# One projection product per image row, output bands added in memory by transfers, and new call orders

## Chip, cores and metric

One core of one Trainium2 chip. The metric is the device time of one execution of the whole program in microseconds (us), the median over runs. The engines are TensorE (PE; PEld is its weight load), VectorE (DVE), ScalarE (ACT), GpSimd (POOL) and the queue of SyncE (SP).

## The reference, cut to what matters

The input is 32 images of 128 channels and 56 x 56 pixels, float32. Four layers follow one another, each `x + something(x)` or a masked `x`:

```
L0  flat maximum per channel -> drop box of 5 x 5 around it; channel gate from
    sigmoid(w2 relu(w1 mean(x))), the 38 highest channels are masked and rescaled
L1  p = w_in x (16 maps);  fs = fft2(p);  mag = mean_m |fs|
    energy[bin] over 90 angle bins, smoothed; two peaks -> gain(ky, kx)
    x = x + w_out ifft2(fs * gain).real
L2  the same with one peak and another gain
L3  x = x + dwconv3x3(x);  x = x + ffn(x)
    x = x + window attention(x)          # 7 x 7 windows, 4 heads, linear attention
    x = x + dwconv3x3(x)                 # here: tap_b
    x = x + ffn(x)                       # here: ffn_b_in, relu_b, ffn_b_out, ffn_add_b
```

L1 and L2 take their 16 maps from the same tensor in the kernel: the projection has three sets of 16 maps (the maps of L1, the change that L1 makes to the maps of L2, and the maps of L2), 48 in all.

## The kernel before

The program runs a loop over steps. In step i the attention half ("att") works on image i, the middle ("mid": the first depthwise convolution and the first FFN) on image i + 1, the front ("front": L0 to L2) on image i + 2, and the load with its maximum ("pre") on image i + 3. Five engines each hold one hand-written list of calls per step, `step_`, and run it in order; semaphores are the only tie between them. Steps 1 to 28 are alike.

Names and lines that matter here (lines as in the profile):

- `project` (L1671, PE): for each of the 56 image rows two products, each with 128 x 56 weights (the row's pixels) and 24 columns, one half of the 48 maps each, into the lower and the upper half of the partitions of one PSUM bank. `take_projection` (L491, ACT) copies 21 rows at a time to `proj_sb`.
- `rows_dft` (L1685, PE): per set of 16 maps, 8 products with 56 x 112 weights (two maps by 56 rows) and 58 columns; the two halves of the partitions go to two banks. Transform k waits for the copy of transform k - 1. `take_rows` (L497, ACT) copies; `columns_dft` (L1696 to L1699) follows.
- `power` (L1051), `weigh` (L1056), `fold`, `energies` (L1714), `peaks` (L1068 to L1115), `scale_spectra` (L1124): the frequency branch on DVE with TensorE and ACT between. `inverse` (L1722) and `inverse_rows` (L1730) go back; `spread_maps` on SP's queue takes the maps to memory and back in another layout (L394, L399); `expand` (L1741) and `expand_add` (L1137, DVE) add them to the image.
- `maximum` (L979) and `where_maximum` (L983), DVE, over the whole plane of 3136 pixels.
- `tap_b` (L1249, DVE): 8 taps for each of 4 chunks of 14 rows, in place in `x6`, which shares memory with `yz`. Tap n belongs to chunk n // 8; its last tap raises `x6_ready`.
- `ffn_b_in` (L1874), `relu_b` (L638), `ffn_b_out` (L1884): the second FFN over 8 bands of 7 rows (392 pixels). `ffn_add_b` (L1260, DVE) adds the product to `x6` and raises `out_ready`. `store` (L443, GpSimd's queue) writes a chunk, two bands, to the output.
- `cubes_and_residual` (L437, GpSimd): cubes of the keys, 8 per image, in the same queue as `store` and behind it.
- `add_position` (L1175), `query_cubes` (L1186), `take_y` (L1220), DVE; `project_keys` (L1774), `project_queries` (L1784), `query_statistics` (L1803), `keys_values` (L1818), `attend` (L1830), PE; `take_queries` (L554), `query_squares` (L581), `key_squares` (L574), ACT: parts of the attention that the new lists move.

A float32 product leaves two records in the trace, so the counts of TensorE's rows are twice the calls'.

## Time and profile before

| | |
|---|---|
| median of 3 runs | 5093.27 us (5092.66 to 5100.4) |
| the profiled execution, whole | 5108.89 us |
| its span, first to last instruction | 5106.8 us |
| PE busy | 4542.1 us (89%) |
| PEld busy | 3225.3 us (63%) |
| DVE busy | 4533.4 us (89%) |
| ACT busy | 3197.6 us (63%) |
| POOL busy | 677.7 us (13%) |

Busy time is the union of an engine's instructions; waits on semaphores are not in it. Products on PE are pipelined and their ends are modelled. Each wait is put down to the engine whose work came last before the waiting instruction. A busy share over the whole span is an average over parts of a step with different limits, so the rows further down are taken by step and by part of a step.

### The profile page before, as it was taken

To read this page: it belongs to the slowest core of one execution; us is meant where nothing else is said; L and a number is where in the kernel's file an instruction comes from. 1 tells how busy PE (TensorE), PEld (TensorE's weight loads), DVE (VectorE), ACT (ScalarE), POOL (GpSimd) and SP (SyncE) were. 2 spreads that over 40 slices of the span, in tenths; PEclk is the share of its full clock that TensorE was granted. 3 is DMA by queue.
4 is the path that set the end of the run, shared out by engine and by line. 5 is a ranking of instruction groups with operands and counts; after the bars stand their busy time and mean duration, and the time that the engine had idled before them with its cause. 6 is when DMAs were issued, how large, how long until landed. Compare 5 with 4: busy or idle time off the path is not lost.

```text
span 5106.8 us, 129587 instructions
## 1 busy us (share of the span) xinstructions
PE 4542.1 (89%) x50448; PEld 3225.3 (63%) x50448; DVE 4533.4 (89%) x9092; ACT 3197.6 (63%) x9735; POOL 677.7 (13%) x656
## 2 busy tenths in 40 slices
PE   4699999999999999999999989999989999988987
PEld 4466666666666666666666666666666666666655
DVE  4699999999999999999999999899999999999875
ACT  1266666566665566666577666566666667675555
POOL 1011111111111011111011111011111111111111
PEclk8799999999999999999999999999999999999998
DMA  1000011100011100010100010100011100101000
GB/s 58 20 21 27 20 33 33 33 21 27 20 33 33 33 16 32 21 33 33 33 17 31 20 33 33 33 16 32 21 33 33 33 24 24 33 21 33 20 14 14
DMA packets 83850, 140.19 MB, mean 27 GB/s; under 512 B 65953, under 2 KB 66579, under 8 KB 78995
## 3 DMA queue, kind: packets, MB, share of 16 engines
q1 hardware_dynamic: 73004, 80.52, 5.3%
q0 software_dynamic: 10240, 51.39, 2.5%
q8 instruction: 405, 6.64, 0.5%
q14 instruction: 201, 1.65, 0.1%
HBM read 67.64 MB, written 64.23 MB: 26 GB/s over the span
## 4 chain that ended last, share of the span: by engine, by line
PE 48%; DVE 32%; issue 7%; ACT 7%; DMA 3%; POOL 1%; SPq 1%; DVEq 0%; ACTq 0%; POOLq 0%
DVE yz L1249 8%; DVE work L1152 8%; PE FB L1762 5%; PE FB L1671 4%; PE FB L1754 4%; PE BM L1803 4%; PE QY L1861 3%; PE KV L1774 3%; PE KV L1844 2%; PE QY L1844 2%; PE FB L1714 2%; PE BM L1784 2%; PE FB L1741 2%; PE KV L1854 2%; DVE i L983 2%
## 5 line engine op out<-in xcount | busy, mean ns | idle before, releaser
L1152 DVE SCALAR_TENSOR_TENSOR work<-x2p,wts,work 128x784 f32<-128x784 f32 x1024 | 1081.2, 1061 | 9.5 <-ACT work L539 0.7
L1249 DVE SCALAR_TENSOR_TENSOR yz<-x5p,wts,yz 128x784 f32<-128x784 f32 x1024 | 1052.9, 1031 | 36.5 <-ACT yz L629 23.0
L437 POOL TENSOR_TENSOR k<-k 128x512 f32<-128x512 f32 x256 | 368.5, 1440 | 1752.7 <-ACT k L574 1431.0
L1884 PE MATMUL QY<-hid_b,wts 128*128 128x392 f32 x1024 | 389.3, 508 | 47.2 <-DVE x5p L1236 33.8
L443 POOL DMA_DIRECT2D out_dram<-yz x128 | 70.5, 551 | 2672.0 <-DVE yz L1260 2664.3
L1762 PE MATMUL FB<-hid_f,wts 128*128 128x392 f32 x1024 | 414.3, 529 | 6.5 <-DVE x4w L1166 3.0
L1754 PE MATMUL FB<-work,wts 128*128 128x392 f32 x1024 | 398.6, 512 | 12.5 <-DVE x2p L1137 9.8
L574 ACT ACTIVATE k<-k 128x128 f32<-128x128 f32 x1024 | 302.3, 301 | 141.8 <-DVE k L1179 135.0
L547 ACT ACTIVATE hid_f<-FB,b,wts 128x392 f32<-128x392 f32 x512 | 321.4, 677 | 83.3 <-PE FB L1754 75.0
L596 ACT ACTIVATE k<-k,kst 128x128 f32<-128x128 f32 x1024 | 327.3, 390 | 8.3
L1791 PE MATMUL KV<-wts,x4w 128*128 128x128 f32 x2048 | 296.8, 289 | 39.9 <-ACT vk L566 39.9
L1803 PEld LDWEIGHTS BM<-onecol,q 128*64 128x64 f32 x8192 | 266.9, 139 | 103.3 <-issue 53.3
L1774 PEld LDWEIGHTS KV<-wts,x4w 128*128 128x128 f32 x2048 | 265.0, 198 | 99.6 <-issue 83.1
L1884 PEld LDWEIGHTS QY<-hid_b,wts 128*128 128x128 f32 x1024 | 176.8, 190 | 225.8 <-ACT hid_b L638 81.5
L1791 PEld LDWEIGHTS KV<-wts,x4w 128*128 128x128 f32 x2048 | 259.9, 195 | 87.4 <-ACT vk L566 60.5
L1803 PE MATMUL BM<-onecol,q 128*64 128x1 f32 x8192 | 286.0, 199 | 31.9 <-ACT q L554 29.9
L638 ACT ACTIVATE hid_b<-KV,b,wts 128x392 f32<-128x392 f32 x256 | 171.0, 677 | 224.8 <-PE KV L1874 224.8
L1774 PE MATMUL KV<-wts,x4w 128*128 128x128 f32 x2048 | 299.9, 291 | 2.4 <-DVE k L1175 2.4
L586 ACT ACTIVATE k<-k 128x128 f32<-128x128 f32 x1024 | 300.1, 297 | 0.6 <-POOL k L437 0.6
L623 ACT ACTIVATE yT<-KV,wts 128x392 f32<-128x392 f32 x256 | 139.5, 584 | 253.4 <-PE KV L1854 250.0
L1818 PEld LDWEIGHTS QY<-vk,k 64*64 64x64 f32 x8192 | 147.1, 132 | 225.7 <-issue 221.8
L1818 PE MATMUL QY<-vk,k 64*64 64x66 f32 x8192 | 180.2, 224 | 106.6 <-DVE yz L1220 61.6
(239 smaller groups left out, 10221.1 us busy)
## 6 DMA issues: line engine op xcount, KB each, us to landing
img<-in_x_dram SPq DMA_DIRECT2D x32, 1568.0 KB, 6.8
out_dram<-yz POOLq DMA_DIRECT2D x128, 392.0 KB, 2.6
maps_dram<-xe_sb SPq DMA_DIRECT2D x128, 98.0 KB
scr<-maps_dram SPq DMA_DIRECT2D x256, 49.0 KB, 2.0
tabs<-in_tabs_dram SPq DMA_DIRECT2D x1, 1891.0 KB
wts<-in_wts_dram SPq DMA_DIRECT2D x1, 817.5 KB
img<-in_sel_dram SPq DMA_DIRECT2D x1, 306.2 KB
rows<-in_rows_dram SPq DMA_DIRECT2D x3, 64.0 KB
```

What stands on the lines that cost most here:

```text
L437: nc.gpsimd.tensor_tensor(k3[:, r % 2, :, :], k2[:, :, :], k1[:, :, :], ALU.mult).then_inc(k3_ready, 1)
L547: A(hid_f[:, j, :], F[j][:, 0:BPIX], ACT.Relu, scale=wat["f0_s1"][:, j:j + 1], bias=b1[:, j:j + 1]).then_inc(hf_ready, 1)
L596: last = A(k3[:, r % 2, p, :], k3[:, r % 2, p, :], ACT.Copy, scale=kst[:, 3, p:p + 1])
L1152: ins = V.scalar_tensor_tensor(d, x2v[:, c * CROW + dy:(c + 1) * CROW + dy, dx:dx + W], wat["dw0"][:, taps[k]:taps[k] + 1], d, ALU.mult, A ...
L1249: ins = V.scalar_tensor_tensor(d, x5v[:, c * CROW + dy:(c + 1) * CROW + dy, dx:dx + W], wat["dw1"][:, taps[k]:taps[k] + 1], d, ALU.mult, A ...
L1754: M(F[j][:, 0:BPIX], wat["f0w1"][:, j * C:(j + 1) * C], work[:, r * BPIX:(r + 1) * BPIX], start=True, stop=True).then_inc(hf_ps, 1)
L1762: ins = M(F[2][:, 0:BPIX], wat["f0w2"][:, j * C:(j + 1) * C], hid_f[:, j, :], start=(j == 0), stop=(j == 1))
L1774: ins = M(KV0[:, p * C:(p + 1) * C], x4w[:, w:w + 2, :].rearrange("p a b -> p (a b)"), wat["wkv"][:, 0:C], start=True, stop=True)
L1791: ins = M(KV1[:, p * C:(p + 1) * C], x4w[:, w:w + 2, :].rearrange("p a b -> p (a b)"), wat["wkv"][:, C:2 * C], start=True, stop=True)
L1803: ins = M(BM[e, at:at + 1], t[:, w, :], onecol[:, :], start=True, stop=True)
L1818: ins = M(kvq[d, w % 2, p, :], k3[e, r % 2, p, d], vk[e, r % 2, p, :, h, :], start=True, stop=True)
L1884: ins = M((BY, BQ)[r % 2][:, 0:BPIX], wat["f1w2"][:, j * C:(j + 1) * C], hid_b[:, r % 2, j, :], start=(j == 0), stop=(j == 1))
```

## The change

- `project` makes one product per image row, with 48 columns; even rows go to the lower half of the partitions, odd rows to the upper half. `take_projection` takes 20, 20 and 16 rows. `proj_sb` holds even rows on the lower and odd rows on the upper partitions.
- `rows_dft` makes 16 products per set with 56 x 64 weights; half t of the partitions goes to half t of the partitions of one bank, and sets alternate between two banks. Only transform 2 waits for a copy (that of transform 0). The tables of `columns_dft` are permuted to fit.
- `ffn_add_b` is gone. ACT copies each band to `ob_sb` (two halves); GpSimd's queue stores `x6` as soon as a chunk's taps are done, and a second transfer per band adds `ob_sb` to the output in memory.
- `take_y` waits for the four stores of the image before instead of `out_done`; `box` waits for older drops.
- `t_sb`, `mag_sb`, `dwcw` and `mixw` move into memory that other buffers use at other times.
- All four `step_` lists are reordered; the end of each is below. The two calls of the maximum change their place only: their functions are the same in both kernels, over the whole plane.

```diff
-PROW = 21
+PROW = 20
...
-        projw = sb("projw", [C, 2, 3, MP])
+        projw = sb("projw", [C, 3, NM])
...
-        proj_sb = sb("proj_sb", [SLOT + W, 3 * MP, H])
+        proj_sb = sb("proj_sb", [C, 3 * NM, 32])
+        ob_sb = sb("ob_sb", [C, 2, BPIX])
...
             def store(i, c):
-                pool.wait_ge(out_ready, i * NB + 2 * c + 2)
+                pool.wait_ge(x6_ready, i * NCH + c + 1)
                 pool.dma_start(y_d[i, :, c * CROW * W:(c + 1) * CROW * W],
-                               x6[:, c * CROW * W:(c + 1) * CROW * W]).then_inc(out_done, 16)
+                               x6[:, c * CROW * W:(c + 1) * CROW * W]).then_inc(x6_stored[c], 16)
+
+            def add_to_output(i, r):
+                pool.wait_ge(x6_stored[r // 2], (i + 1) * 16)
+                pool.wait_ge(out_ready, i * NB + r + 1)
+                pool.dma_start(y_d[i, :, r * BPIX:(r + 1) * BPIX], ob_sb[:, r % 2, :], accum_op=ALU.add).then_inc(out_done[r % 2], 16)
 
             def step_(i):
                 for r in range(NB):
                     cubes_and_residual(i, r)
+                store(i, 0)
                 for c in range(NCH):
-                    store(i, c)
+                    if c + 1 < NCH:
+                        store(i, c + 1)
+                    add_to_output(i, 2 * c)
+                    add_to_output(i, 2 * c + 1)
...
+            def take_output(i, r):
+                act.wait_ge(ob_ps, i * NB + r + 1)
+                if r >= 2 or not first(i):
+                    act.wait_ge(out_done[r % 2], (i * (NB // 2) + r // 2) * 16)
+                A(ob_sb[:, r % 2, :], (BY, BQ)[r % 2][:, 0:BPIX], ACT.Copy).then_inc(out_ready, 1)
...
-                if c >= 2:
+                if c >= 2 or not first(i):
                     dve.wait_ge(x0_ready, i * NCH + c - 1)
...
-                    dve.wait_ge(out_done, i * 16 * NCH)
+                    for c in range(NCH):
+                        dve.wait_ge(x6_stored[c], i * 16)
...
-            def ffn_add_b(i, r):
-                dve.wait_ge(ob_ps, i * NB + r + 1)
-                dve.wait_ge(x6_ready, i * NCH + r // 2 + 1)
-                o = x6[:, r * BPIX:(r + 1) * BPIX]
-                V.tensor_tensor(o, (BY, BQ)[r % 2][:, 0:BPIX], o, ALU.add).then_inc(out_ready, 1)
...
-                    at = (h % PROW) * 3 * MP
+                    at, e = (h % PROW) // 2 * 3 * NM, (h % 2) * SLOT
...
-                    for g in range(2):
-                        ins = M(F[b][g * SLOT:g * SLOT + W, at:at + 3 * MP], x2v[:, 1 + h, 1:1 + W],
-                                projw[:, g, :, :].rearrange("p s m -> p (s m)"), start=True, stop=True)
+                    ins = M(F[b][e:e + W, at:at + 3 * NM], x2v[:, 1 + h, 1:1 + W],
+                            projw[:, :, :].rearrange("p s m -> p (s m)"), start=True, stop=True)
...
-                else:
-                    pe.wait_ge(q_ready, i * 3 + k)
-                for a in range(MP // 2):
+                if k == 2:
+                    pe.wait_ge(q_ready, i * 3 + 1)
+                for a in range(MP):
                     for t in range(2):
-                        ps_, at = slice(t * SLOT, t * SLOT + W), k * MP + 2 * a
-                        ins = M(F[t][0:R2, a * 2 * KX:(a + 1) * 2 * KX], proj_sb[ps_, at:at + 2, :].rearrange("p m h -> p (m h)"),
+                        ps_, at = slice(t * SLOT, t * SLOT + W), k * NM + 2 * a
+                        ins = M(F[k % 2][t * SLOT:(t + 1) * SLOT, a * 2 * KX:(a + 1) * 2 * KX], proj_sb[ps_, at:at + 2, :].rearrange("p m h -> p (m h)"),
                                 tab("dftw")[ps_, :], start=True, stop=True)
```

The end of a step and the start of the next in the lists, written as calls in order (k for keys and q for queries of the next image):

```
DVE before  peaks(1, 15..16) scale_spectra(1) tap_b 28..31 ffn_add_b 4..7 add_position(k0) relu_keys(k0)
            | expand_add 0..4 query_cubes(q0) add_position(k1) relu_keys(k1) key_reciprocals(k0) key_variance(k0) tap_f 0
DVE after   peaks(1, 16) scale_spectra(1) tap_b 28..31 add_position(k0) relu_keys(k0) query_cubes(q0)
            expand_add 0..3 add_position(k1) tap_f 0 relu_keys(k1) key_reciprocals(k0) key_variance(k0)
PE before   ffn_b_out 5 inverse(1) inverse_rows(1) ffn_b_in 6, 7 ffn_b_out 6, 7 project_keys(k0) expand 0..2 project_queries(q0)
PE after    ffn_b_out 5 inverse(1) inverse_rows(1) ffn_b_in 6, 7 project_keys(k0) ffn_b_out 6 project_queries(q0)
            ffn_b_out 7 expand 0..3 project_keys(k1) project_values(0) project_queries(q1)
ACT before  relu_b 5 take_transposed(1) take_inverse(1) relu_b 6, 7 key_squares(k0) take_queries(q0) query_squares(q0)
ACT after   relu_b 4 take_output 3, 4 relu_b 5 take_transposed(1) take_output 5 take_inverse(1) relu_b 6, 7 take_output 6
            take_queries(q0) query_squares(q0) key_squares(k0) take_output 7
```

## Rows read from the trace of the kernel before

**Rows 1.** The page's head: span and instruction count.

```profile
span 5106.8 us, 129587 instructions
```

**Rows 2.** Busy us and (x instructions) by stretch: steady middle, one step, part of attention.

```profile
192.40:4624.70 4432.30, 4035.26 (x45449) 2869.02 (x45448) 4057.41 (x8144) 2877.49 (x8796) 600.24 (x576) 0.98 0.09 28
2497.90:2648.70 150.80, 137.17 (x1570) 97.51 (x1569) 140.78 (x283) 99.73 (x304) 20.73 (x20) 1.00 0.09 28
2590.00:2620.00 30.00, 29.18 (x476) 20.98 (x474) 28.48 (x78) 29.21 (x108) 6.49 (x6) 1.00 0.01 3
```

**Rows 3.** Waits of DVE, 192.4 to 4624.7: for whom, us in total, times, longest.

```profile
DVE yz L1260 <- PE QY L1884: 115.1, 56, 3.4
...
DVE es L1068 <- PE FB L1714: 24.8, 30, 8.1
...
DVE wm L1056 <- ACT mag_sb L515: 13.6, 16, 2.6
```

**Rows 4.** Timeline of DVE, end of one step: start us, us, what, [idle before].

```profile
2690.19 0.64 DVE L1124 TENSOR_TENSOR spec<-spec,gain 112x464 f32<-112x464 f32 x1
2690.74 4.24 DVE L1249 SCALAR_TENSOR_TENSOR yz<-x5p,wts,yz 128x784 f32<-128x784 f32 x4
2694.90 1.03 DVE L1260 TENSOR_TENSOR yz<-QY,yz 128x392 f32<-128x392 f32 x2
2699.30 0.57 DVE L1260 TENSOR_TENSOR yz<-QY,yz 128x392 f32<-128x392 f32 x1 [3.36 <-PE QY L1884]
2700.61 0.57 DVE L1260 TENSOR_TENSOR yz<-QY,yz 128x392 f32<-128x392 f32 x1 [0.75 <-PE QY L1884]
2701.51 0.69 DVE L1175 TENSOR_TENSOR k<-KV,pos 128x512 f32<-128x512 f32 x1 [0.32 <-PE KV L1774]
...
2702.84 2.61 DVE L1137 TENSOR_TENSOR x2p<-FB,x2p 128x392 f32<-128x392 f32 x5
```

**Rows 5.** Timeline of PE, the same end of a step.

```profile
2690.88 1.77 PE L1722 MATMUL FB<-tabs,spec 112*116 112x224 f32 x8 [0.69 <-DVE spec L1124]
...
2695.04 1.58 PE L1874 MATMUL KV<-yz,wts 128*128 128x392 f32 x4
...
2700.41 1.05 PE L1774 MATMUL KV<-wts,x4w 128*128 128x128 f32 x8
2701.60 0.94 PE L1741 MATMUL FB<-scr,wout 32*128 32x392 f32 x6
2702.46 0.93 PE L1784 MATMUL BM<-x4w,wts 128*128 128x392 f32 x2
```

**Rows 6.** Groups by line and shape, whole run: x count | busy us, mean ns | idle before.

```profile
L1260 DVE TENSOR_TENSOR yz<-QY,yz 128x392 f32<-128x392 f32 x256 | 140.9, 561 | 143.8 <-PE QY L1884 143.8
L1186 DVE SCALAR_TENSOR_TENSOR q<-q,cols 128x392 f32<-128x392 f32 x256 | 164.6, 643 | 20.0 <-PE QY L1830 10.6 <-ACT q L581 9.1
L554 ACT ACTIVATE q<-BM 128x392 f32<-128x392 f32 x256 | 126.5, 494 | 56.2 <-PE BM L1784 52.0
L581 ACT ACTIVATE q<-q,cols 128x392 f32<-128x392 f32 x256 | 161.3, 630 | 2.9
```

**Rows 7.** Transfers: issue by GpSimd (ns min/median/max), landing of these stores, the image loads.

```profile
L443 POOL DMA_DIRECT2D out_dram<-yz x128: 539/539/710, 380.8 to 5102.5; - x128
...
DMA to landing us min/median/max: 2.6/2.6/4.1
...
img<-in_x_dram SPq DMA_DIRECT2D x32, 1568.0 KB, 6.8
```

**Rows 8.** Groups of PE by line and shape, whole run.

```profile
L1671 PE MATMUL FB<-projw,x2p 128*56 128x24 f32 x7168 | 200.7, 210 | 14.5 <-DVE x2p L1046 10.0 <-issue 4.5
L1685 PE MATMUL FB<-tabs,proj_sb 56*112 56x58 f32 x1536 | 97.7, 267 | 22.2 <-ACT hid_f L497 21.0 <-ACT proj_sb L491 1.1
L1803 PE MATMUL BM<-onecol,q 128*64 128x1 f32 x8192 | 286.0, 199 | 31.9 <-ACT q L554 29.9
L1830 PE MATMUL QY<-kbd,q 64*64 64x66 f32 x8192 | 183.1, 228 | 3.0
```

More of the change, by code:

```diff
@@ L704, in step_ @@
                 if att:
+                    key_sixths(i, 4)
                     take_kv(i, 3)
+                    take_queries(i, 5)
+                    spread_values(i, 4)
+                    take_values(i, 4)
+                    query_eps(i, 3)
+                    query_squares(i, 5)
                 if front:
@@ L790, in step_ @@
                 if att:
[L791 to L800 removed]
+                    take_output(i, 0)
                 if front:
@@ L1509, in step_ @@
                 if front:
-                    peaks(j, 0, 1)
+                    for s in range(5, 8):
+                        peaks(j, 0, s)
+                if att:
+                    tap_b(i, 13)
+                if front:
+                    peaks(j, 0, 8)
                 if att:
@@ L1522, in step_ @@
                 if front:
-                    peaks(j, 0, 7)
+                    for s in range(11, 14):
+                        peaks(j, 0, s)
+                if att:
+                    tap_b(i, 14)
+                if front:
+                    peaks(j, 0, 14)
                 if att:
@@ L1526, in step_ @@
                 if front:
-                    peaks(j, 0, 8)
-                if att:
-                    ffn_add_b(i, 0)
-                if front:
-                    for s in range(9, 11):
-                        peaks(j, 0, s)
+                    peaks(j, 0, 15)
                 if att:
@@ L1575, in step_ @@
                 if front:
-                    for s in range(8, 10):
+                    for s in range(4, 13):
                         peaks(j, 1, s)
@@ L1580, in step_ @@
                 if front:
[L1581 to L1586 removed]
+                    peaks(j, 1, 13)
                 if att:
@@ L2020, in step_ @@
                     rows_dft(j, 2)
+                if att:
+                    turn(i, 5)
+                if front:
                     columns_dft(j, 1)
+                    fold(j, 0)
+                    energies(j, 0)
                 if att:
```

548 lines of the change are left out of this document (272 added, 276 removed).

## The prediction

> **What bounds the kernel now.** I read the busy times by stretch first [rows 1, 2]. The kernel does the same work once per image; in the even middle part 29 steps take 4432.3 us, 152.8 us each, and the fastest steps take 150.8. In one such step VectorE (DVE) is busy 140.8 us, TensorE 137.2 and ScalarE 99.7. So two engines are nearly full, and DVE comes first: its 10.0 idle us are all that lies between its work and the period. ScalarE is far from full over the step, but not everywhere: in the third row of [rows 2], in the attention part, it is busy 29.21 of 30 us.
>
> Next the waits of DVE over those 29 steps [rows 3]. The largest by far is the wait of the adds that this change removes (L1260, `ffn_add_b`) for the product that they take: 115.1 us, 4.0 per step. Then come two waits on the frequency branch: the copy of the energies (L1068), 24.8, and the channel sum of the magnitudes (L1056), 13.6.
>
> Last I read the end of a step in order of time [rows 4, 5], since that is where the 4.0 us lie. DVE multiplies the second spectrum by its gain at 2690.19 (L1124), does four taps to 2694.98, and starts `expand_add` of the next image at 2702.84 (L1137). Call the end of the last tap T; the gap from T to `expand_add` is 7.86 us. In it DVE works on four adds and on the keys (1.03 + 0.57 + 0.57, then 0.69 and a relu of the same size, 3.55 in all) and waits the rest. Two chains run through this gap. One goes from the scaled spectrum over two inverse transforms (L1722 at 2690.88), the two map transfers and `expand` (L1741 at 2701.60). The other is TensorE's own: the last two bands from T on (L1874 at 2695.04), the next keys (L1774 at 2700.41), then `expand`. Both end at about the same time.
>
> **The bands that DVE no longer adds.** Eight adds of 0.561 us leave DVE per image [rows 6]: 4.49 us. Four stand ahead of L1124, among taps that never wait, so they come off the path whole: 2.24 us. The other four stand in the gap, and there something else is late next: with them gone DVE waits for `expand`, whose two chains the change does not shorten. The new TensorE order even puts `project_queries` (0.93, [rows 5]) ahead of `expand`, with `expand` then at about T + 7.2 instead of T + 6.6. I count the second four at nothing; if the gap closed with them, the price would be up to 2.25 of work and 4.0 of wait. One step moves into the gap: `query_cubes` of the next image (L1186, 0.643, [rows 6]), which came after `expand_add`: 0.64 us off. Gain of this part: 2.88.
>
> **What takes the adds' place.** ScalarE copies each band from PSUM: the nearest row is the take of the queries, 392 columns from PSUM, 494 ns [rows 6], so 8 x 0.494 = 4.0 us per image. They stand in the last third of the step, where ScalarE waits for products anyway, so they cost nothing there; only `take_output(7)` stands at the boundary. In exchange `take_queries` and `query_squares` of the next image now come ahead of `key_squares`, before `expand` is done. ScalarE sets the pace of the attention part [rows 2], so starting it earlier counts. I bound this between a loss of 0.5 (the copy alone) and a gain of 1.1 (0.494 + 0.630, the two that moved, [rows 6]), and take 0.5 gained.
>
> GpSimd's queue gets twelve transfers per image for four. `add_to_output` of bands 2c and 2c+1 is issued behind `store(c+1)`, so it waits for the taps of the next chunk, and behind all of them stand the next image's key cubes. The copy of band r+2 waits until the transfer of band r has landed, since `ob_sb` has two halves. Issue costs 0.54 us; the old store, 392 KB, lands 2.6 us after issue [rows 7]. The adding transfer carries half the bytes but must also read what it adds to; the trace shows no such transfer. I bound it between 2.6 and 5.2 (a read of that length, then the write) and take 3. Before the buffer is needed, TensorE has three band halves to do at 1.34 us (the last four took 2695.04 to 2700.41, [rows 5]): 4.0 us, less 1.1 for two issues, leaves 2.9 us in which a landing is hidden. So nothing at 3 us, and 2.3 us per step at 5.2. The cubes of the next image queue behind the last transfer, but need its key squares as well; those come at about T + 8.5, the last issue at T + 9.5, and the old trace started them no sooner, so nothing. The four waits of `take_y` on the stores and the reversed wait of `keys_values` lie many us after what they wait for: nothing.
>
> **The projection.** 112 products per image become 56 with twice the columns. The old ones are 224 records per image of 200.7/7168 = 28.0 ns each, 6.27 us [rows 8]. Does a record with 48 columns cost more than one with 24? A record with one column and 64 weight columns costs 286.0/8192 = 34.9 ns [rows 8], so at this size the moving columns do not set the price. 112 records cost 3.1 us at 28.0 ns, 3.9 at 34.9, and 6.27 if columns did count; I take 3.3, so 3.0 us off TensorE.
>
> **The row transforms.** 24 products become 48, on 64 x 64 corners. Old: 48 records per image of 97.7/1536 = 63.6 ns, 3.05 us. New: 96 records. Attention's product (L1830) uses all four corners of the array in turn and takes 22.4 ns per record [rows 8]; here only two corners alternate, so I take twice that, 44.7 ns, 4.29 us: 1.2 us more. The bounds are 2.15 us (four corners) and 8.6 (no two run together). The changed wait lets transforms 0 and 1 run without the copy between them.
>
> The trace has no two such products that share a PSUM bank from different halves of the array rows: `attend` and `keys_values` send each half to its own bank, as the old `rows_dft` did. The Trainium skill, TensorEngine Tiling (Array Packing), section Restrictions and Gotchas, says that different row tiles cannot access the same PSUM bank at once; the new `rows_dft` sends both halves to one bank. By that rule the 8.6 us would hold; no run here shows it yet, and it is a rival below.
>
> On balance the frequency branch is earlier by 3.0 - 1.2 = 1.8 us. DVE gains only what it waits for there: (24.8 + 13.6)/29 = 1.3 us per step [rows 3]. I take half, 0.65, since other steps around it are reordered too.
>
> **Nothing else.** `maximum` searched the whole plane before and the diff does not touch its two calls beyond their place, so that item of the change's title is worth nothing. `box` waits for drops that are its own past. The tables and buffers that share memory are ordered by the queues they stand in. The larger memset is once per run.
>
> **The sum.** 2.88 + 0.5 + 0.65 = 4.0 us per image, times 32 images 129 us. Against the profiled execution's span of 5106.8 [rows 1] that is 4978; that execution took 5108.9 in all, the median of the three runs is 5093.3, and I subtract from the median: 4964 us.
>
> **The rivals.** (a) *The gap closes too.* If the new orders have something for DVE to do from T to `expand_add`, the second four adds and their wait count as well: 2.25 + 4.0 more, at most 8.5 in a step with the first part; 5093 - 272 = 4821. Against it: both chains through the gap keep their length. (b) *The gap grows.* With `project_queries` ahead, `expand` 0.6 later and DVE with less to do, and nothing gained in the attention part: 2.88 - 0.6 - 0.5 = 1.8, 5036. For it: both chains end together in [rows 5]. (c) *Row transforms run one by one.* TensorE then has 8.6 - 3.05 - 3.0 = 2.6 us more than before in the stage in which DVE waits for the energies: 4.0 - 0.65 - 2.6 = 0.8 per step, 5068. The rule cited above speaks for it. (d) *Slower: the transfers land late.* The place is the copy of band 4, which stands ahead of `relu_b(5)` on ScalarE; from a landing of 2.9 us on, each us more delays the second inverse transform, the maps and `expand` one for one. From 6.9 us on the change is a loss; at 9 us the step is 2.1 us longer, 5160. The 1568 KB load lands in 6.8 us [rows 7], so 6.9 for 196 KB is far from every row of its size.
>
> **How the numbers follow.** Forecast, 2.5 to 6 us per step (4901 to 5013): 0.55. (a): 0.12. (b): 0.13. (c): 0.10, around 5068, so mostly still faster. (d) or new orders that cost more than they save: 0.10. A difference under 0.2% (10 us) can't be told from no change here. So faster 0.87, the same 0.04, slower 0.09. The range leaves out (d) and the far half of (a): 4870 to 5065.
>
> **What would show it.** Right: DVE's busy time per step falls by 4.4 us to about 136.4, its total waits hardly fall, and the largest is now `expand_add` waiting for `expand`, some 5 us per step. The projection's busy time halves; the row transforms' lies near 4.3 us per image (8 would be rival c). The transfers land in about 3 us, and the copies' idle time names TensorE and not a transfer (a transfer there is rival d). If the waits of DVE fall by 4 us as well, (a) holds. Wrong would be a period that doesn't move although DVE lost its 4.4 us: then TensorE's 137 us were the bound, or the attention part got longer by its new order.

## The result

```
                       median us   lowest to highest     profiled execution
before                 5092.97     5073.75 to 5108.48    span 5106.8
changed                5075.49     5062.43 to 5088.67    span 5086.8, in all 5088.67
changed / before       0.9967      0.9952 to 0.9981 (95%)
```

The change makes the kernel 17 us faster, 0.3%. I had forecast 4964, a gain of 129, and a range of 4870 to 5065 that the result misses by 10 us. The sign is right, the size is not, and the profile shows a loss that no step of the working has.

The page's head and the busy times of the changed kernel answer to [rows 1, 2]: the second line is the same stretch of 4432.3 us, the third one step, the others one boundary between two images. They start at 2670.25; T, the end of the last tap of `tap_b`, is 2670.32 there. Each line has the stretch, its length, the busy us and (x instructions) of PE, PEld, DVE, ACT and POOL in this order, then the granted clock of TensorE as a share of its full level, the busy share of the transfer engines and the GB/s that they moved.

```profile
span 5086.8 us, 126281 instructions
192.40:4624.70 4432.30, 4013.27 (x43660) 2862.32 (x43661) 3937.94 (x7953) 2962.64 (x9029) 782.83 (x801) 0.96 0.17 38
2627.30:2781.00 153.70, 140.98 (x1508) 100.75 (x1507) 136.06 (x275) 102.62 (x312) 26.89 (x28) 0.94 0.17 37
2670.25:2675.25 5.00, 5.00 (x21) 3.28 (x21) 1.08 (x3) 3.19 (x5) 2.33 (x3) 1.00 0.69 153
2675.25:2680.25 5.00, 3.15 (x13) 1.25 (x11) 1.31 (x3) 3.11 (x13) 0.86 (x1) 1.00 0.63 102
2680.25:2685.25 5.00, 4.69 (x17) 3.59 (x18) 2.88 (x6) 2.59 (x10) 2.64 (x3) 0.55 0.50 66
2685.25:2700.25 15.00, 14.02 (x151) 11.09 (x154) 13.75 (x23) 12.72 (x45) 2.18 (x3) 0.70 0.01 3
```

The same stretches of the kernel before, from its T at 2694.98 on:

```profile
2694.98:2699.98 5.00, 5.00 (x16) 2.96 (x16) 1.52 (x4) 3.20 (x5) 0.54 (x1) 1.00 0.47 141
2699.98:2704.98 5.00, 4.81 (x23) 2.44 (x22) 3.94 (x8) 1.93 (x10) 1.05 (x2) 1.00 0.28 100
2704.98:2709.98 5.00, 5.00 (x58) 3.75 (x58) 4.74 (x10) 5.00 (x22) 1.59 (x2) 1.00 0.01 3
2709.98:2724.98 15.00, 12.17 (x178) 8.89 (x177) 14.96 (x26) 14.87 (x51) 5.85 (x4) 1.00 0.01 2
```

VectorE's 140.8 busy us a step are now 136.06, as forecast, and the step did not get shorter: over the 4432.3 us VectorE works 119.5 us less than in [rows 2] and is idle for as much more, 4.1 us a step. From T + 5 to T + 10 TensorE works 3.15 us where it worked 4.81; in the next 5 us its granted clock is 0.55, and 0.70 in the 15 us after that, where it was 1.00. That is the half level, 1.2 GHz, for a part of each stretch.

To see how far one boundary stands for all, I cut 25 steps at the same instructions in both traces and took means (us, from the instructions' starts; "first" is the first of the next image's, `es` the copy of the energies):

```
from -> to                              before   changed
T -> first expand_add                     8.11      9.86
  -> first tap_f                          5.01      4.61
  -> first take_y                        14.34     15.95
  -> first window_conv_add (attention)   55.91     54.99
  -> first tap_b                         12.47     12.48
  -> es                                  20.89     16.64
  -> first scale_spectra                 10.17     12.28
  -> second scale_spectra                21.04     21.10
  -> T                                    4.80      4.80
period                                  152.75    152.71

mean granted clock at T + 10 to 15, 15 to 20, 20 to 30, 30 to 45:
before   0.98  0.98  0.97  0.93
changed  0.61  0.81  0.85  0.98
```

The stretch of the taps (first `tap_b` to T) wins 2.08 us, the attention part 0.92, and the boundary (T to `take_y`) loses 2.96: nothing is left. What the result wins (17 us, 20 between the two profiled executions) lies ahead of the third boundary and behind the 28th, where the pipeline fills and drains: T comes there 15 us earlier, and the drain is 4 us shorter.

The waits of VectorE in the same stretch as [rows 3]. The wait of `ffn_add_b` is gone with the adds; in its place stand the position add of the keys (L1213), the query cubes (L1224) and `expand_add` (L1175), all three at the boundary:

```profile
DVE k L1213 <- PE KV L1795: 149.0, 53, 6.7
DVE q L1224 <- ACT q L601: 83.3, 29, 5.0
DVE x2p L1175 <- PE FB L1762: 55.6, 68, 5.1
DVE es L1106 <- PE FB L1735: 42.9, 58, 5.7
```

The boundary in order of time, answering to [rows 4, 5]: the queues of GpSimd and SyncE, then the lines of ScalarE, VectorE and TensorE that wait:

```profile
2670.62 0.57 POOL L453 DMA_DIRECT2D out_dram<-yz  x1 [7.55 <-DVE yz L1288]
2671.18 1.78 POOL L459 DMA_DIRECT2D out_dram<-ob_sb  x2
...
2671.01 0.83 SPq L404 DMA_DIRECT2D maps_dram<-xe_sb  x2
2675.60 1.70 SPq L409 DMA_DIRECT2D scr<-maps_dram  x4
...
2677.05 0.50 ACT L665 ACTIVATE ob_sb<-QY 128x392 f32<-128x392 f32 x1 [3.06 <-DMA out_dram<-ob_sb]
...
2678.70 0.63 DVE L1224 SCALAR_TENSOR_TENSOR q<-q,cols 128x392 f32<-128x392 f32 x1 [3.08 <-ACT q L601]
2679.94 1.51 DVE L1175 TENSOR_TENSOR x2p<-FB,x2p 128x392 f32<-128x392 f32 x3 [0.61 <-PE FB L1762]
...
2675.99 1.48 PE L1905 MATMUL QY<-hid_b,wts 128*128 128x392 f32 x4
2678.98 0.93 PE L1762 MATMUL FB<-scr,wout 32*128 32x392 f32 x6 [1.52 <-DMA scr<-maps_dram]
```

In the kernel before:

```profile
2695.67 0.83 SPq L394 DMA_DIRECT2D maps_dram<-xe_sb  x2
2698.30 1.70 SPq L399 DMA_DIRECT2D scr<-maps_dram  x4
...
2696.23 0.54 POOL L443 DMA_DIRECT2D out_dram<-yz  x1 [9.10 <-DVE yz L1260]
```

In both, SyncE issues the write of the second layer's maps 0.7 us after T. Before, it can read them back 2.6 us after that; now 4.6 us. Beside the write there are now the store of the last quarter and the bands 4 and 5, all issued between T + 0.3 and T + 2.6; that these are the reason is tested below (e5b). `expand` needs the maps, so it comes late (1.52 us of idle TensorE, until the maps are read), and the clock falls.

ScalarE waits here as well: its copy of band 6 stands 3.06 us for a transfer, and the query cubes of VectorE come later by it. But VectorE is done with them at 2679.33 and waits 0.61 us more for `expand`; on the mean of the 25 boundaries below they end at T + 8.81, 1.1 us ahead of `expand_add`. So the maps set the time, with the copy next behind them.

The groups and transfers that answer to [rows 6 to 8]: projection, row transforms, the copies, and of the adding transfer the issue times and the landing.

```profile
L1692 PE MATMUL FB<-projw,x2p 128*56 128x48 f32 x3584 | 102.4, 218 | 11.9 <-DVE x2p L1084 11.9
L1706 PE MATMUL FB<-tabs,proj_sb 56*64 56x58 f32 x3072 | 104.9, 222 | 1.2 <-ACT proj_sb L511 1.2
L665 ACT ACTIVATE ob_sb<-QY 128x392 f32<-128x392 f32 x256 | 126.1, 492 | 297.3 <-DMA out_dram<-ob_sb 173.8 <-PE QY L1905 123.6
...
L459 POOL DMA_DIRECT2D out_dram<-ob_sb x256: 855/891/1254, 361.6 to 5078.3; - x128
...
DMA to landing us min/median/max: 3.5/4.0/7.9
```

### The profile page after: what moved, and what is told of

The parts are those of the page before. It is cut to its first block and busy times, and to the rows that moved or that the text cites. A ratio compares the mean times of both kernels' runs of the same rounds, so it can differ in the third digit from the quotient of the medians.

```text
span 5086.8 us, 126281 instructions
## 1 busy us (share of the span) xinstructions
PE 4494.2 (88%) x48400; PEld 3202.9 (63%) x48400; DVE 4386.4 (86%) x8836; ACT 3290.0 (65%) x9991; POOL 888.1 (17%) x913
## 5 line engine op out<-in xcount | busy, mean ns | idle before, releaser
L1190 DVE SCALAR_TENSOR_TENSOR work<-x2p,wts,work 128x784 f32<-128x784 f32 x1024 | 1052.3, 1033 | 11.1 <-ACT work L559 1.2
L1783 PE MATMUL FB<-hid_f,wts 128*128 128x392 f32 x1024 | 392.6, 506 | 10.0 <-DVE x4w L1204 6.0
L1812 PE MATMUL KV<-wts,x4w 128*128 128x128 f32 x2048 | 330.5, 311 | 32.4 <-ACT vk L586 32.4
L1795 PEld LDWEIGHTS KV<-wts,x4w 128*128 128x128 f32 x2048 | 293.4, 215 | 79.1 <-issue 61.9
L1812 PEld LDWEIGHTS KV<-wts,x4w 128*128 128x128 f32 x2048 | 289.9, 217 | 67.2 <-ACT vk L586 50.1
L1213 DVE TENSOR_TENSOR k<-KV,pos 128x512 f32<-128x512 f32 x256 | 174.2, 680 | 176.9 <-PE KV L1795 166.1
L1795 PE MATMUL KV<-wts,x4w 128*128 128x128 f32 x2048 | 319.0, 305 | 2.7 <-DVE k L1213 2.7
L665 ACT ACTIVATE ob_sb<-QY 128x392 f32<-128x392 f32 x256 | 126.1, 492 | 297.3 <-DMA out_dram<-ob_sb 173.8
L459 POOL DMA_DIRECT2D out_dram<-ob_sb x256 | 226.2, 928 | 508.1 <-ACT ob_sb L665 504.0
```

The source lines that it names most:

```text
L1190: ins = V.scalar_tensor_tensor(d, x2v[:, c * CROW + dy:(c + 1) * CROW + dy, dx:dx + W], wat["dw0"][:, taps[k]:taps[k] + 1], d, ALU.mult, A ...
L1783: ins = M(F[2][:, 0:BPIX], wat["f0w2"][:, j * C:(j + 1) * C], hid_f[:, j, :], start=(j == 0), stop=(j == 1))
L1795: ins = M(KV0[:, p * C:(p + 1) * C], x4w[:, w:w + 2, :].rearrange("p a b -> p (a b)"), wat["wkv"][:, 0:C], start=True, stop=True)
L1812: ins = M(KV1[:, p * C:(p + 1) * C], x4w[:, w:w + 2, :].rearrange("p a b -> p (a b)"), wat["wkv"][:, C:2 * C], start=True, stop=True)
```

## The experiments

Theories at the start: the transfers cost the boundary its time; the clock falls there for another reason; or the new orders of calls do it. Medians and ratios are against the kernel before, run beside each.

**The adding transfers taken out (e1).**

```diff
-                    add_to_output(i, 2 * c)
-                    add_to_output(i, 2 * c + 1)
...
-                if r >= 2 or not first(i):
-                    act.wait_ge(out_done[r % 2], (i * (NB // 2) + r // 2) * 16)
...
```

> The changed kernel without its eight adding transfers per image and without the waits for them; the second network's bands are still computed and copied, but never reach the output, so that work is left out. Transfer theory: the 17 to 18 us that the boundary between two images is longer by (2.95 us a step from the last spectra tap to the first take_y) come from these transfers, so about 32 x 2.95 = 94 us go and the kernel takes some 4980 us; the copy of band 6 no longer waits 3 us for a transfer, and the maps' transfer issues in 2.6 us again where it took 4.6. Clock theory: the products around the boundary are thinner than before whatever the transfers do, the granted clock falls there as now, and the time stays at 5060 to 5080 us. Order theory: the new order of ScalarE's calls alone costs the boundary its time; 5060 to 5080 us as well, with the clock of the boundary at 1.00.

5005.06 us, ratio 0.9813 (0.9795 to 0.983). 70 us of the loss hang on these transfers, or on ScalarE's wait for them, which goes with them (e2 and e4 tell the two apart). Period 150.20; the maps' read back starts at T + 4.44 (mean of 25) where the changed kernel has 5.24 and the kernel before 3.39: the store of the last quarter is still there, and now it is issued ahead of the maps' write (at T + 0.30, the write from T + 0.68 on). The kernel before has a store of the same size beside the write, that of the third quarter, but issues it after the write's start (T + 1.24); its last store comes at T + 6.49.

**The same transfers without the addition (e2).**

```diff
-... ob_sb[:, r % 2, :], accum_op=ALU.add).then_inc(out_done[r % 2], 16)
+... ob_sb[:, r % 2, :]).then_inc(out_done[r % 2], 16)
```

> The changed kernel with the same eight transfers per image, in the same places and of the same bytes, but written plainly over the output and not added to it, so the sum with the stored image is left out. If it is the adding that is slow (0.89 us to issue and 4.0 us to land against 0.54 and 2.7 of the plain stores), most of the 94 us go: 4985 to 5010 us. If it is the place in the queue (a band's transfer behind the next store, one channel for all), nothing goes: 5060 to 5080 us. Clock theory and order theory: 5060 to 5080 us.

5107.31 us, 1.0016 (1.0002 to 1.0031): slower than with the addition. Each plain transfer is cheaper, issued in 0.54 us and landed in 2.8 (with the addition 0.89 and 4.0), yet the read back starts at T + 5.61 and the first `expand_add` at 10.50. So it is not the price of adding, and what fits is that transfers of this size run in the same 3 us as the maps' write. Why the maps come later still beside the plain ones isn't settled: bands 4 and 5 are issued at T + 0.93 and 1.45 on the mean, with the addition at 0.90 and 1.46. This run also clears ScalarE's copies: they wait 10.7 us in all for a transfer, not 173.8, the next queries are copied at T + 5.93 and not 6.92, and the boundary is no shorter.

**The new projection alone in the kernel before (e3).** The products, row transforms and their copies of the changed kernel, with the old lists of calls.

```diff
-        projw = sb("projw", [C, 2, 3, MP])
+        projw = sb("projw", [C, 3, NM])
...
-        proj_sb = sb("proj_sb", [SLOT + W, 3 * MP, H])
+        proj_sb = sb("proj_sb", [C, 3 * NM, 32])
...
```

> The kernel before with the new projection alone: one product per image row, the row transforms by parity, the old lists of calls, the residual still added by VectorE. The projection took 6.27 us an image and takes 3.2, so the spectra branch of the front comes 1.8 to 3 us earlier. Prediction's step: half of 1.3 us of waits on es and on the weights of the mix go, 0.65 x 32 = 21 us, 5072 us. If that branch has slack everywhere, 5090 us, no difference; if the front's thinner products cost the clock there, 5095 to 5110 us.

5116.16 us, 1.0044 (1.0028 to 1.006). All nine stages agree with the kernel before to 0.15 us; first tap to `es` is 20.90 for 20.89. In the old order the branch has slack and its 3 us buy nothing. Its median is 22 us above that of the kernel before, but the two executions profiled differ by 4 us (5113.25 and 5108.89), which is what the periods give; so the traces don't place the rest.

**Another order in GpSimd's queue (e4).**

```diff
-                store(i, 0)
                 for c in range(NCH):
-                    if c + 1 < NCH:
-                        store(i, c + 1)
+                    store(i, c)
                     add_to_output(i, 2 * c)
                     add_to_output(i, 2 * c + 1)
```

> The changed kernel with GpSimd's queue in another order: store of quarter c, then both bands that are added to it, then the next store, so that no band waits in the queue behind a store of two bands later. Transfer theory, by the place in the queue: band 4's transfer no longer stands behind the store of the last quarter, is issued as soon as its copy is done, the copy of band 6 loses its wait of 3 us, and up to 1.5 to 3 us a step go: 4980 to 5030 us. But a band's transfer now waits for the store just issued to land (2.7 us), which can cost the copies as much again: 5065 to 5090 us. Clock theory: the time follows the clock of the boundary, 5060 to 5080 us.

5138.99 us, 1.0081 (1.0063 to 1.0099), worse than either end of what I expected. The bands are issued earlier than in the changed kernel: band 4 at T - 3.01, band 5 at T - 0.80, the last store at T + 0.30 as there, band 6 at 6.25 (means; in the changed kernel 0.90, 1.46, 0.35 and 7.58). That leaves band 5 and the store beside the maps' write, whose read back starts at 5.63, and puts band 6 among the reads of the maps. `expand_add` comes at 11.36. ScalarE's copy of band 6 no longer waits for a transfer (the next queries are copied at T + 5.86), so that wait isn't what lengthens the boundary here.

**Transfers held until the maps are back (e5, e5b).** The narrow form of the transfer theory. In e5 band 4 goes ahead of the last store, and that store, bands 6 and 7 wait for the maps; in e5b band 5 as well, and the copy of band 7 moves behind the next image's first calls (not shown). The diff is that of e5b.

```diff
                     cubes_and_residual(i, r)
+                    if r == 0 and not first(i):
+                        add_to_output(i - 1, 7)
                 store(i, 0)
-                for c in range(NCH):
-                    if c + 1 < NCH:
-                        store(i, c + 1)
-                    add_to_output(i, 2 * c)
-                    add_to_output(i, 2 * c + 1)
...
+                store(i, 2)
+                add_to_output(i, 2)
+                add_to_output(i, 3)
+                add_to_output(i, 4)
+                if front:
+                    pool.wait_ge(maps_in[1], (i + 2) * MAPS + MAPS)
+                store(i, 3)
+                add_to_output(i, 5)
+                add_to_output(i, 6)
...
```

> The changed kernel with other places for three transfers: band 4 is added ahead of the store of the last quarter (its copy is done 7 us before the image's last tap), and that store and the bands 6 and 7 are held until the next image's maps have been read back. Nothing is left out. Transfer theory, now in its narrow form (the store and the bands issued 0.35 to 2.7 us after the last tap slow the maps' write, whose read back then starts at 5.24 us instead of 3.39): the read back starts at 3.4 to 3.9 us again, the first expand_add at 7.9 to 8.4 us instead of 9.86, TensorE idles less ahead of it, the clock of 10 to 15 us after the tap rises from 0.61 to over 0.9, and 2 to 3 us a step go: 4980 to 5010 us. If the maps are slowed by something else, or the clock falls because of the new order of the products, 5060 to 5090 us.

> As the run with the held store, and band 5 is held as well, so that no transfer of the output overlaps the maps' write and read; the copy of band 7 moves behind the first calls of the next image, as its half of the buffer comes free later. Nothing is left out. If the transfer of band 5, issued 1.35 us ahead of the last tap and landing about 3 us after it, still slows the maps, this one is 5 to 15 us faster than the other (4970 to 5000); if only the store and bands 6 and 7 did, the two are equal; if the late copy of band 7 holds up the next image's keys_values, this one is 10 to 60 us slower.

e5: 5012.02 us, 0.9837 (0.9802 to 0.9872). e5b: 5005.41 us, 0.9818 (0.9782 to 0.9854). All the work is done, every byte is moved, and the boundary's loss is gone (T to `take_y` 27.95 and 27.56, in the kernel before 27.46): with other places for the last store and the bands behind it the change is worth 89 us and not 17. The transfers of e5b at one boundary (T = 2781.99), SyncE and GpSimd:

```profile
2782.67 0.82 SPq L404 DMA_DIRECT2D maps_dram<-xe_sb  x2
2785.25 1.70 SPq L409 DMA_DIRECT2D scr<-maps_dram  x4
...
2775.75 0.86 POOL L459 DMA_DIRECT2D out_dram<-ob_sb  x1 [1.03 <-ACT ob_sb L676]
2788.81 0.57 POOL L453 DMA_DIRECT2D out_dram<-yz  x1 [12.20 <-DMA scr<-maps_dram]
```

The read back starts 2.6 us after the write again. Over the kernels, what moves beside the maps' write, which starts at 0.7 (means of 25 steps, us after T):

```
                 moved beside the write          read back   expand_add
held, band 5 too nothing                            3.28        8.09
before           third store, issued at 1.24        3.39        8.11
held             band 5, issued at -0.81            4.14        8.48
no adds          last store, issued at 0.30         4.44        8.85
changed          last store, bands 4 and 5          5.24        9.86
plain writes     the same, faster issued            5.61       10.50
bands first (e4) band 5 at -0.80, last store 0.30   5.63       11.36
```

Whatever was issued shortly ahead of the write made it late, but not in the order of the bytes: e4 has less beside the write than the changed kernel and reads back later. In turn, the changed kernel's bands 4 and 5 land in 5.5 and 6.1 us on the mean, band 3 and bands 6 and 7, issued away from the write, in 3.7.

**TensorE kept busy ahead of `expand` (e7, e6, e9).** Six extra products in the changed kernel (e7), in the held one (e6), and two in the changed kernel (e9). `keep_busy` multiplies the query weights into a PSUM bank that `expand` overwrites; a product takes 0.69 us.

```diff
                 if att:
                     ffn_b_out(i, 7)
+                if att and mid and front:
+                    keep_busy(i, j)
                 if front:
                     expand(j, 0)
```

> The changed kernel with the same six extra products ahead of the first expand product and nothing else changed: the transfers stay as slow as they are and the first expand_add stays at about 9.9 us after the last tap. Clock theory: TensorE is busy in the 7.5 to 10 us where it is busy a third of the time now, the granted clock of the next 20 us stays at 1.00, and up to 32 x (15.95 - 14.34) = 52 us go from the stretch up to take_y: 5020 to 5050 us. If the clock has no share in the loss, because those 20 us are bound by ScalarE or VectorE: 5070 to 5085 us, though the clock is 1.00.

> As the run with the held store, with six extra products of 448 columns (0.3 to 0.5 us each) on TensorE ahead of the next image's first expand product, whose result nobody reads. If the clock still falls behind the boundary there, the extra products keep it at 1.00 and win another 10 to 40 us over that run; if it doesn't fall any more, they cost nothing or up to 32 x 0.5 = 16 us where they run on into the moment at which the maps arrive.

> The changed kernel with two extra products (0.69 us each, two passes) ahead of the next image's first expand product; with six the products ran to 11.0 us after the last tap and put expand_add off by 2.1 us, and the kernel still lost nothing. Two end at about 8.4 us, before the maps arrive, so expand_add stays at 9.9. If the granted clock of the boundary is what most of the loss is, two products hold it (above 0.9 in the 10 to 15 us after the tap where it is 0.61), the 20.6 us from expand_add to take_y shrink to about 18 to 18.5, and the kernel takes 4995 to 5025 us. If the late maps themselves are what costs, the clock may rise and the time stays at 5060 to 5085 us.

e7: 5086.29 us, 0.9975 (0.996 to 0.999); e6: 5081.75, 0.9971 (0.9952 to 0.9991). Six products were too many: they run to T + 11.1 and put `expand_add` off to 11.98. e6 prices that: against e5 the first `expand_add` is 3.5 us later and the period 2.1 longer, 70 us in all. But e7 shows the other side: with `expand_add` 2.1 us later than in the changed kernel it takes about as long (ratios 0.9975 and 0.9967), and the mean clock of T + 10 to 15 is 1.00 for 0.61. e9 separates the two: 5024.96 us, 0.986 (0.983 to 0.9891). Maps and `expand_add` as late as in the changed kernel (5.15 and 9.80), the clock at 1.00, 0.88, 0.83, and `expand_add` to `take_y` 18.17 us instead of 20.56. So about 50 of the 70 us come through the clock (changed less e9). The other 20 (e9 less e5b) would be the direct cost of the late maps; the intervals of these two overlap, so that share is rough.

**The late maps put into the kernel before (e12).** Eight reads for four, the same bytes.

```diff
-                for g in range(4):
-                    at = 2 * NM * g + NM * layer
+                parts = (1, 2)[layer]
+                n = CROW // parts
+                for g in range(4):
+                    at = 2 * NM * g + NM * layer
+                    for p in range(parts):
...
```

> The kernel before with one edit: the maps of the second spectral layer are read back in eight transfers and not in four, so SyncE issues four more (0.42 us each) and the first expand product comes some 1.7 us later; the bytes are the same and nothing is left out. It puts the late maps of the changed kernel alone into the kernel before. If late maps cost the boundary what the change lost there (1.75 us directly and the clock behind it), the first expand_add comes at 9.8 us after the last tap, the clock of the next 20 us falls below 0.9, and the kernel takes 32 x 1.7 to 32 x 3 = 55 to 95 us more: 5150 to 5190 us. If the boundary has slack, or the loss belongs to the new orders, 5090 to 5110 us.

5236.23 us, 1.0269 (1.0219 to 1.0318), 140 us more and well past what I expected; why it is twice the loss of the changed kernel isn't settled. TensorE and its clock from T = 2754.62 on:

```profile
2759.62:2764.62 5.00, 3.27 (x18) 1.65 (x16) 2.78 (x5) 1.28 (x8) 1.06 (x2) 0.97 0.34 110
2764.62:2769.62 5.00, 5.00 (x15) 2.85 (x14) 3.24 (x7) 3.34 (x11) 1.22 (x2) 0.50 0.00 0
2769.62:2784.62 15.00, 12.17 (x149) 9.39 (x148) 12.59 (x21) 12.52 (x46) 2.86 (x3) 0.73 0.01 1
...
2762.83 0.93 PE L1744 MATMUL FB<-scr,wout 32*128 32x392 f32 x6 [1.73 <-DMA scr<-maps_dram]
```

The mean first `expand_add` comes at 9.86, as in the changed kernel, and the clock follows in the same way (0.65, 0.74, 0.81, 0.93). With old orders, old projection and no transfer from GpSimd's queue added, late maps alone lower the clock. The order theory falls with this run and e5b, which keeps the new orders of calls on the other engines (but for ScalarE's copy of band 7), as far as the boundary goes.

**Work taken out of VectorE's taps (e10, e11).** On e5b: the search for the maximum's place, then the maximum as well, moved into VectorE's idle time behind T.

```diff
-                if pre:
-                    where_maximum(i + 3)
...
                     tap_b(i, 31)
+                if pre:
+                    where_maximum(i + 3)
                 if mid:
                     add_position(i + 1, 0)
```

> The run that holds three transfers, with the search for the place of the maximum (one instruction of 3.4 us an image) moved out of the spectra taps to the place right behind the last tap, where VectorE waits for the next image's first keys (it adds the position 3.9 us after the tap). Nothing is left out. If VectorE's queue bounds the taps' stretch, as the prediction has it for the four adds, 3.4 us a step go: 32 x 3.4 = 109 us less than that run, about 4896 us. If the taps' stretch waits for the front's chain (TensorE, ScalarE), half of it or less: 4950 to 5000. Clock: the boundary now follows a stretch in which TensorE works more densely, so it is not thinner than before.

> As the run with one search moved, and the maximum itself (3.4 us an image as well) moved too: the maximum right behind the last tap, its place behind the first position add, ahead of the query cubes. If both fit the 8.1 us that VectorE has nothing to do in, another 3.4 us a step go (about 4790 us); the second one reaches past the moment the query cubes are ready by about half a microsecond, so a loss of up to 0.6 us at the boundary comes against it: 4800 to 4830 us. If the taps' stretch is no longer bound by VectorE after the first move, this one wins nothing over it or loses up to 20 us.

e10: 5005.93 us, 0.9815 (0.9786 to 0.9845), the same as e5b. e11: 5023.26, 0.9851 (0.9822 to 0.9879). I expected up to 109 us from the first and got none. VectorE's wait for the energies, first in e5b, then in e10:

```profile
DVE es L1119 <- PE FB L1748: 42.2, 60, 2.9
```

```profile
DVE es L1119 <- PE FB L1748: 147.1, 60, 6.3
```

It grew by 105 us, which is what was moved: 3.42 us for each of the 29 to 30 steps in that stretch, 99 to 103. The stretch from the first `scale_spectra` to the second took 21.17 and takes 21.16 us, with VectorE idle 4.04 of them instead of 0.65. e11 shows the same ahead of it: from the first tap to `es` it takes 16.59 us for e10's 16.79, with VectorE idle 4.67 of them instead of 1.43. Its 17 us are lost at the boundary, where the first `expand_add`, behind the moved calls in VectorE's list, comes at 9.15 for 8.06. So in the changed order the front's chain sets the pace of the taps, and VectorE only fills it.

**The old projection in the held kernel (e14).** e3 the other way round, on e5b.

```diff
-        projw = sb("projw", [C, 3, NM])
+        projw = sb("projw", [C, 2, 3, MP])
...
-        proj_sb = sb("proj_sb", [C, 3 * NM, 32])
+        proj_sb = sb("proj_sb", [SLOT + W, 3 * MP, H])
...
```

> The run that holds three transfers, with the projection and the row transforms of the kernel before (two products an image row and one by one transforms; 6.27 us an image for the projection where the new one takes 3.2). Prediction's view, by VectorE's queue: the four adds give 2.24 us a step whatever the projection does, and the projection half of 1.3 us, so this run is 20 us slower than that one: 5025 us. By the front's chain, which bounds the taps' stretch once the adds are gone: the 3.1 us of projection and 1.0 us of row transforms come back into the stretch from the first tap to the mix, at least 2 us of them a step show: 5070 to 5130 us.

5254.39 us, 1.0289 (1.0247 to 1.0331): 249 us more than e5b. Its waits of VectorE for the energies and for the last attention bands, which stand behind the front's products in TensorE's new order, and its row transforms, which now wait for the copies:

```profile
DVE es L1111 <- PE FB L1741: 148.3, 56, 9.6
DVE x5p L1280 <- PE QY L1888: 110.4, 64, 7.0
...
L1712 PE MATMUL FB<-tabs,proj_sb 56*112 56x58 f32 x1536 | 111.8, 291 | 59.8 <-ACT hid_f L520 55.2 <-issue 3.4 <-ACT proj_sb L514 1.1
```

First tap to `es` takes 24.57 us for 16.73, with VectorE idle 9.09 of it. Counted from the first tap, in the median step the projection ends 2.9 us later, and the second and third row transforms last from 9.2 to 13.0 us where the new ones last from 6.5 to 8.5, as the old layout needs the copy between them.

**Two products where TensorE idles after the boundary of the held kernel (e13).**

```diff
                     expand(j, 2)
+                if att and mid and front:
+                    keep_busy(i)
...
                     project_queries(i + 1, 1)
+                if att and mid and front:
+                    keep_busy(i)
```

> The run that holds three transfers, with one extra product (0.69 us, nobody reads it) in each of the two places in which TensorE idles longest after the boundary there: ahead of the fourth expand product (0.65 us idle) and behind the second queries product (0.85 us idle). If what is left of the loss is the clock, it stays above 0.95 for the 15 to 30 us after the last tap, where it is 0.79 and 0.86, and up to 1 us a step goes: 4970 to 4995 us. If the products between those places are already dense and the clock falls by what comes later, or the extra products push the chain by as much as they save: 5000 to 5015 us.

5003.54 us, 0.9803 (0.9762 to 0.9844): no different from e5b. TensorE was fuller and the clock no higher (T + 15 to 20 and 20 to 30: 0.76 and 0.80, in e5b 0.79 and 0.86).

## Why the prediction was wrong

*What bounds the kernel.* "DVE comes first" was the wrong base. It fits the order before (e3: the taps' stretch stays 20.9 us though the projection is 3 us shorter). In the changed order it does not hold: in the held kernel, 3.4 us of VectorE's work taken out change nothing (e10), and a slower front is paid in full (e14).

*Four adds ahead of the gap, 2.24, and half of 1.3 us of waits, 0.65.* The stretch won 2.08 of these 2.89. The number is near by luck, since the split was wrong: with the adds gone and the orders new, the old projection makes the stretch 7.8 us longer, not 0.65 (e14). Nor does the projection win alone (e3); the adds taken out of the old order were not run.

*The other four adds counted at nothing, `expand_add` kept at T + 7.86, `query_cubes` moved into the gap for 0.64.* This is the step that failed. The mean first `expand_add` went from 8.11 to 9.86, and T to `take_y` from 27.46 to 30.42: 2.96 us lost where I had 0.64 won. I let two chains through the gap keep their length and never asked what else moves bytes while the maps do: the maps' read back went from T + 3.39 to 5.24, and with the transfers out of its way `expand_add` is at 8.09 again (e5b). The 0.6 us that the working gives `expand` for the new TensorE order, and that the sum leaves out, cost nothing there: it starts at T + 7.13 (7.2 forecast). The 0.64 of `query_cubes` didn't come even there.

The trace of before had the price in view, though not the transfers as its cause. At one of its boundaries (T = 3303.62) the maps are read back at T + 4.93, not at 3.32 as at the boundary of [rows 4], and `expand` waits 3.13 us for them:

```profile
3308.62:3313.62 5.00, 1.87 (x13) 1.44 (x14) 1.95 (x3) 1.28 (x8) 1.06 (x2) 0.93 0.36 120
3313.62:3318.62 5.00, 5.00 (x14) 1.69 (x12) 1.97 (x4) 1.13 (x2) 1.22 (x2) 0.50 0.00 0
...
3313.23 1.68 PE L1741 MATMUL FB<-scr,wout 32*128 32x392 f32 x6 [3.13 <-DMA scr<-maps_dram]
```

T to `take_y` is 36.4 us there and 26.8 at the next boundary, 9.5 more, with an `expand` that starts 3.0 us later than at the boundary of [rows 5].

*The adding transfer.* Issue 0.891 us (taken: 0.54), landing 4.0 (taken: 3, bounds 2.6 to 5.2), 7.9 at the longest. I charged it only to ScalarE's copies. That wait was found too: 173.8 us for a transfer in the copies' row, the sign named for rival (d); at a typical boundary the copy of band 4 waits 1.5 us and that of band 6 2.7. But e2, e4 and e5b show the price to be paid by the maps. The Trainium skill, DMA: Bandwidth & Descriptors, section "Anatomy of one DMA — SWDGE (gpsimd) path", fits a transfer from GpSimd with 2.0 us and the bytes over 436 GB/s, an estimate of 2.5 us for a band and 2.9 for a store. The plain ones measured 2.8 and 2.7, the adding one is 1.5 above that estimate.

*The attention part, 0.5.* It won 0.92, within the bounds of -0.5 to 1.1.

*The projection, 3.3 us an image.* 102.4/32 = 3.20, and 102.4/3584 = 28.6 ns a record: twice the columns cost nothing, as argued.

*The row transforms, 4.29 us.* They took 104.9/32 = 3.28, or 34.1 ns a record against 44.7 taken. So rival (c) falls: 3.28 us for 96 records leave no room for the 8.6 that one-by-one records would take. The rule of the Trainium skill, TensorEngine Tiling (Array Packing), section Restrictions and Gotchas, that different row tiles can't use one PSUM bank at the same time, shows no cost here. The measurement decides.

*The rivals.* The result lies nearest to (c) and to the range's end, but neither (c) nor (d) is its cause as I put them. The range leaves out the 5068 of (c) too, though it is said to leave out (d) and half of (a) only. Rival (b), "the gap grows", had the right place and 0.6 us where 2.96 came, by another mechanism. No rival had the clock. [rows 2] showed 0.98 for the whole and 1.00 in a full step, and I read it as settled.

*What would show it.* VectorE's busy time (136.06 for 136.4) and the projection came as written. Its waits, which were to fall hardly at all, rose by 4.1 us a step. The largest wait is not `expand_add` (55.6 us) but the keys' add (149.0). The sign of a wrong forecast, "a period that doesn't move although DVE lost its 4.4 us", is what happened, and neither of the two causes offered with it was the one.

*What stays open.* Even the held kernel ends 41 us above the forecast. Per step it won 2.68 us and not 4.03: 1.91 in the taps (2.89 forecast), 0.88 in the attention part (0.5), nothing at the boundary (0.64). For the taps e10, e11 and e14 give the reason, the front's chain. At the boundary two things are in sight, and neither is shown to be the cause. VectorE waits 61.0 us in all (4.6 in the changed kernel) for the key cubes on GpSimd, which stand behind the held transfers in its queue. And the clock still falls 15 us behind T, in 19 of 25 steps, and e13 did not lift it, so what lowers it there isn't settled. That TensorE's thinner work ahead of `expand` lowers the clock right behind is shown by e9 and e12; that the same holds for the later drop was tried and not shown.

## What to carry to other kernels

When a change moves or adds transfers, list every transfer that is in flight beside the ones on the critical chain, and ask who reads back what: here a store and two bands, moved away from the maps' write by 6 to 7 us, were worth 70 us. Where an engine waits little before a change, work taken off it pays only until the next chain is as long; test that by taking more off it. And an idle time of TensorE on a full path, here 1.5 us, can cost more behind the gap than in it, so read the granted clock by short stretches and not over the whole.

## What the hardware showed that I had not expected

- The maps' write, two transfers of 98 KB, went from issue to read back in 2.6 us alone (e5b) and in 4.6 us beside 784 KB from GpSimd's queue (392 + 2 x 196); plain writes of the same bytes delayed it more than the adding ones (read back 5.61 against 5.24 us after T).
- An adding transfer of 196 KB issues in 0.89 us and lands in 4.0; a plain one in 0.54 and 2.8 (e2).
- TensorE idle for about 1.5 us at one place (7.14 to 8.7 us after T in a typical step of the changed kernel) was followed by a granted clock of 0.55 in the next 5 us. In e12 an idle time of 1.73 us at that place was followed by 0.50, in the kernel before one of 3.13 us by 0.50 as well.
- Products with 56 x 64 weights, from two halves of the array's rows into one PSUM bank, took 34.1 ns a record, a little over half of the 63.6 of the larger ones that they replace.
